# Batch-axis attention: weighing the values by matmuls over blocks of 16 sequences x 8 tokens

## The edit

The weighing becomes 16 groups of 8 tokens (v), two groups to a strip. The values are projected token group by token group, so that the 128 partitions are 16 sequences x 8 tokens, and kept with zero pads between heads. Softmax keeps its probabilities as 16 keys x 8 tokens per slot; each pair is copied out to all 16 keys (GpSimd), transposed by TensorE and kept by ScalarE with the same partitions. For each strip eight transfers within SBUF write, one per token r, the partitions of token r into the columns of token r of a zero-filled block; three blocks take turns, two over the products' buffers and one over the later home of the merged latent weights. 32 matmuls per strip, in four groups of 32 output partitions, weigh all 16 queries of 8 tokens at once, and ScalarE stores the result with the v bias. Output projection and norm follow once all strips are done, in natural order and with two sets of norm buffers. The merged weights are fetched once the seventh strip is weighed.

```diff
@@ -131,8 +131,8 @@
     CHAIN = 4
-    def __init__(self, nc, ctx, tag, keep, turned_psum, place=lambda b: b, addend=None):
-        self.place, self.addend = place, addend
+    def __init__(self, nc, ctx, tag, keep, turned_psum, place=lambda b: b, addend=None, count=B):
+        self.place, self.addend, self.count = place, addend, count
@@ -782,9 +782,11 @@
         self.merged = (to_keys_dram, to_out_dram)
     def open_merged(self, ctx):
-        sb = lambda name, shape: ctx.enter_context(self.nc.sbuf_tensor(f"mla_{name}", shape, F32))
-        self.to_keys, self.to_out = sb("to_keys", [P, DH, self.H, self.DC]), sb("to_out", [P, self.H // 2, D])
-        return [(self.to_keys[:], self.merged[0]), (self.to_out[:], self.merged[1])]
+        size = DH * self.H * self.DC
+        self.merged_home = ctx.enter_context(self.nc.sbuf_tensor("mla_merged_home", [P, 2 * size], F32))
+        self.to_keys = self.merged_home[:, 0:size].rearrange("p (c h d) -> p c h d", c=DH, h=self.H)
+        self.to_out = self.merged_home[:, size:2 * size].rearrange("p (k d) -> p k d", d=D)
+        self.merged_loads = [(self.to_keys, self.merged[0]), (self.to_out, self.merged[1])]
@@ -840,56 +842,79 @@
     MASKED = -10000.0
     PAIRS, SLOT, TI = L // 2, inputs.SLOT, 16
     NT = T // SLOT
-    PB, WB = 6, 4
-    BOTH_FOLDED = 8
-    PAIR_ORDER = (0, 1, 2, 3, 4, 5, 7, 6)
+    PB, EB = 4, 3
+    R = 8
+    STRIPS = T // TI
+    VG = T // R
     slots = lambda i: min(2 * i + 3, L)
-    place = lambda n: L - 1 - n
+    TAILED = sum(slots(i) < L for i in range(PAIRS))
...
         sem = lambda name: new_semaphore(nc, keep, f"bat_{name}")
...
-        q, k, v = sb("q", [P, DH, L, T]), sb("k", [P, DH, L, T]), sb("v", [P, DH, L, T])
...
+        q, k = sb("q", [P, DH, L, T]), sb("k", [P, DH, L, T])
         prod = sb("prod", [P, PB, L, T])
-        probs = sb("probs", [P, PAIRS, 2, L, TI])
...
+        probs = sb("probs", [P, PAIRS, 2, 2, L, R])
+        turned = sb("turned", [P, STRIPS, 2 * H, L])
+        values = sb("values", [P, VG, H // 2, 3, HD])
...
         q_bias = sb("q_bias", [P, DH])
-        weighted = [t[:, c] for t in (q, k) for c in range(DH)]
...
+        att = q
+        flat_prod = prod[:].rearrange("p u l t -> p (u l t)")
+        BLOCK = R * 2 * H * L
+        blocks = [latent.merged_home[:], flat_prod[:, 0:BLOCK], flat_prod[:, BLOCK:2 * BLOCK]]
+        by_lane = [t.rearrange("p (r x l) -> p r x l", r=R, x=2 * H) for t in blocks]
         wide_ps = ps("wide_ps", [P, NT, 512])
-        scores = ps("scores", [P, 2, 2, L, TI])
...
-        out_ps, normT = out_norm_ps[:, 0, 0:D], out_norm_ps[:, 1, 0:D]
+        scores = ps("scores", [P, 2, 2, 2, L, R])
+        out_ps = scores[:].rearrange("p u a v m r -> p u (a v m r)")[:, :, 0:D]
+        turned_ps = ps("turned_ps", [P, 2, 512])
...
-        norm = Norm(nc, ctx, "ba_n", keep, normT, place=place)
...
+        block_loaded = [sem(f"block_loaded{n}") for n in range(EB)]
...
+        norms = [Norm(nc, ctx, f"ba_n{k}", keep, turned_ps[:, k, 0:D], place=lambda n, k=k: 2 * n + k, count=L // 2) for k in range(2)]
         QUARTERS = T * L // 512
-        PROJECTIONS = [(name, g, c) for g in range(QUARTERS) for name in "qk" for c in range(DH)] + [("v", g, c) for g in range(QUARTERS) for c in range(DH)]
...
+        PROJECTIONS = [(name, g, c) for g in range(QUARTERS) for name in "qk" for c in range(DH)]
+        QK = len(PROJECTIONS)
+        pairs_of = lambda i: probs[:, i].rearrange("p a v m r -> p (a v) m r")
         has_keys = lambda i: (2 * i // (L // QUARTERS) + 1) * 2 * DH
...
         def _(sp):
-            fetch(sp, merged_loads, merged)
+            sp.wait_ge(turn_kept, PAIRS)
+            for s in range(STRIPS):
+                if s < 2:
+                    sp.wait_ge(blocks_clear, s + 1)
+                elif s == 2:
+                    sp.wait_ge(last_block_clear, 1)
+                need(sp, weighed, s - EB + 1)
+                for r in range(R):
+                    sp.dma_start(by_lane[s % EB][r::R, r], turned[r::R, s]).then_inc(block_loaded[s % EB], 16)
+            sp.wait_ge(weighed, STRIPS - 1)
+            fetch(sp, latent.merged_loads, merged)
         @block.gpsimd
         def _(pool):
+            nc.gpsimd.memset(values[:, :, :, 1, :], 0.0).then_inc(pads_clear, 1)
+            nc.gpsimd.memset(blocks[0], 0.0).then_inc(blocks_clear, 1)
+            for i in range(TAILED):
+                n = slots(i)
+                pool.wait_ge(probs_ready, i + 1)
+                nc.gpsimd.tensor_copy(pairs_of(i)[:, :, n:L, :], pairs_of(i)[:, :, n - 1, :].unsqueeze(2).to_broadcast([P, 4, L - n, R])).then_inc(tail_ready, 1)
+            pool.wait_ge(summed, 4 * PAIRS - 2)
+            nc.gpsimd.memset(blocks[1], 0.0).then_inc(blocks_clear, 1)
             for n in range(L):
-                norm.gpsimd(pool, n)
+                norms[n % 2].gpsimd(pool, n // 2)
         @block.tensor
         def _(pe):
-            column = {"q": 0, "k": D, "v": 2 * D}
+            column = {"q": 0, "k": D}
             def project(first, last):
                 for j in range(first, last):
@@ -900,133 +925,167 @@
                         ins = nc.tensor.matmul(wide_ps[:, j % NT, :], w_qkv[:, i, lo:lo + P], keep["xT"][:, i, g * 512:(g + 1) * 512], start=(i == 0), stop=(i == DH - 1))
                     ins.then_inc(proj_ready, 1)
-            def sum_products(j):
-                i = PAIR_ORDER[j]
-                need(pe, shifted, j - 1)
+            def project_values(first, last):
+                for g in range(first, last):
+                    j = QK + g
+                    need(pe, proj_copied, j + 1 - NT)
+                    for i in range(DH):
+                        ins = nc.tensor.matmul(wide_ps[:, j % NT, 0:D], keep["xT"][:, i, g::VG], w_qkv[:, i, 2 * D:3 * D], start=(i == 0), stop=(i == DH - 1))
+                    ins.then_inc(proj_ready, 1)
+            def sum_products(i):
+                need(pe, shifted, i - 1)
                 for a in range(2):
                     l = 2 * i + a
...
                                 t = tg * SLOT + th * TI
-                                ins = nc.tensor.matmul(scores[tg * SLOT:(tg + 1) * SLOT, j % 2, a, 0:l + 1, :], gather[:, c, th, :], prod[:, u % PB, 0:l + 1, t:t + TI],
+                                ins = nc.tensor.matmul(scores[tg * SLOT:(tg + 1) * SLOT, i % 2, a, :, 0:l + 1, :], gather[:, c, th, :],
+                                                       prod[:, u % PB, 0:l + 1, t:t + TI].rearrange("p m (v r) -> p v m r", r=R),
                                                        start=(c == 0 and th == 0), stop=(c == DH - 1 and th == 1), skip_group_check=True)
                         ins.then_inc(summed, 1)
-            def spread_probs(u, side):
...
-            def add_up(u):
...
+            def turn(i):
+                if slots(i) < L:
+                    pe.wait_ge(tail_ready, i + 1)
+                else:
+                    pe.wait_ge(probs_ready, i + 1)
+                need(pe, turn_kept, i - 1)
+                for a in range(2):
+                    for th in range(2):
+                        at = (2 * a + th) * P
+                        ins = nc.tensor.transpose(turned_ps[:, i % 2, at:at + P], probs[:, i, a, th].rearrange("p m r -> p (m r)"), keep["ident"][:])
+                ins.then_inc(turn_ready, 1)
+            def weigh(s):
+                n = s % EB
+                pe.wait_ge(block_loaded[n], 16 * R * (s // EB + 1))
+                need(pe, att_kept, s + 1 - NT)
+                for c in range(DH):
+                    for th in range(2):
+                        g, half = 2 * s + th, (2 * c + th) * R * L
+                        for e in range(2):
+                            for j in range(NT):
+                                h = (H // DH) * c + 2 * j + e
+                                padded = values[:, g, h // 2, :, :].rearrange("p s d -> p (s d)")[:, e * HD:e * HD + SLOT]
+                                ins = nc.tensor.matmul(wide_ps[j * SLOT:(j + 1) * SLOT, s % NT, half:half + R * L], padded, by_lane[n][:, :, th * H + h, :],
+                                                       start=(e == 0), stop=(e == 1), skip_group_check=True)
+                ins.then_inc(weighed, 1)
             def out(n):
-                pe.wait_ge(attT_copied, n + 1)
-                need(pe, norm.var_ready, n)
+                need(pe, norms[n % 2].var_ready, n // 2)
                 for c in range(DH):
-                    ins = nc.tensor.matmul(out_ps, attT[:, n % 2, c * T:(c + 1) * T], w_out[:, c, :], start=(c == 0), stop=(c == DH - 1))
+                    ins = nc.tensor.matmul(out_ps[:, n % 2, :], att[:, c, n, :], w_out[:, c, :], start=(c == 0), stop=(c == DH - 1))
...
             project(qk(0), qk(1))
...
+            for i in range(6):
+                project(qk(1) + 2 * i, qk(1) + 2 * (i + 1))
+                sum_products(i)
+                if i >= 3:
+                    turn(i - 3)
```

(200 more changed lines are left out.)

54 lines of the change are left out of this document (5 added, 49 removed).

## The computation

```python
def _L1_attn_ref(query, q_proj, q_bias, k_proj, k_bias, v_proj, v_bias, out_proj, out_bias):
    H = 16
    L, N, E = query.shape          # 16 sequences, 128 tokens, 256 features
    ...
    q = split_heads(query @ q_proj.T + q_bias) * scale
    k = split_heads(query @ k_proj.T + k_bias)
    v = split_heads(query @ v_proj.T + v_bias)
    scores = jnp.einsum('nhld,nhkd->nhlk', q, k)
    causal = jnp.tril(jnp.ones((L, L), dtype=bool))
    scores = jnp.where(causal, scores, jnp.float32(-10000.0))
    attn = jax.nn.softmax(scores, axis=-1)
    ctx = jnp.einsum('nhlk,nhkd->nhld', attn, v)
    ctx = ctx.transpose(2, 0, 1, 3).reshape(L, N, h * d)
    return ctx @ out_proj.T + out_bias
...
    x = _layernorm(x + _L1_attn_ref(x, ...), axis=-1)
```

## Where the time went without the edit

| | before |
|---|---|
| time, median of 3 runs | 1338.5 us (1333.3 to 1339.5) |
| span of the profiled execution | 1342.8 us |
| PE busy | 1216.3 us (91%) |
| DVE busy | 963.7 us (72%) |
| ACT busy | 548.1 us (41%) |
| POOL busy | 247.9 us (18%) |
| stage of the change, start to end | 724.0 to 917.5 us |
| of it 811 to 865 us: PE, DVE busy, granted clock | 49.85, 47.74 us, 0.94 |
| of it 865 to 905 us | 37.41, 30.87 us, 1.00 |
| of it 905 to 917.5 us | 9.75, 6.79 us, 1.00 |

### One profiled run, no edit

One profiled execution on the slowest core, in us unless ns is written; L12 is line 12 of the kernel. 1 busy time (PEld: TensorE's weight loads), 2 busy tenths in 40 slices (PEclk: granted clock), 3 DMA queues, 4 the chain that ended last, 5 costly groups with the idle time before them and its releaser, 6 DMA issues. The chain is left out here.

```text
span 1342.8 us, 24716 instructions
## 1 busy us (share of the span) xinstructions
PE 1216.3 (91%) x9191; PEld 787.9 (59%) x9206; DVE 963.7 (72%) x2211; ACT 548.1 (41%) x1473; POOL 247.9 (18%) x327
## 2 busy tenths in 40 slices
PE   9799999899988989798999989997999999789965
PEld 3677888677753333345555447776777777434432
DVE  1799987689977878668984999874447787853325
ACT  4111112445525667564452210014777777332212
POOL 4000000122210111304331000111000000136751
PEclk9899989899988999999999979999999999989997
DMA  7011222200002232070001000004800000459556
GB/s 234 21 41 47 76 56 91 54 2 2 2 1 93 73 113 81 25 145 1 1 1 63 1 1 1 1 1 152 240 17 17 24 21 16 118 157 265 105 106 262
DMA packets 82339, 91.71 MB, mean 68 GB/s; under 512 B 25232, under 2 KB 65702, under 8 KB 81958
## 3 DMA queue, kind: packets, MB, share of 16 engines
q1 hardware_dynamic: 73820, 77.16, 19.6%
q0 software_dynamic: 6272, 9.25, 3.8%
q10 hardware_dynamic: 2128, 3.71, 0.8%
HBM read 68.26 MB, written 21.84 MB: 67 GB/s over the span
## 5 line engine op out<-in xcount | busy, mean ns | idle before, releaser
L401 DVE TENSOR_REDUCE gqa_x_slots<-gqa_scores 128x8 f32<-128x1024 f32 x64 | 78.4, 1226 | 29.6 <-PE gqa_scores L288 20.6
L1527 DVE TENSOR_REDUCE mla_neg_max<-mla_scores 128x8 f32<-128x1024 f32 x32 | 39.2, 1225 | 75.3 <-PE mla_scores L1392 49.7
L1474 ACT ACTIVATE mla_probs<-mla_scores,mla_neg_max 128x128 f32<-128x128 f32 x256 | 90.3, 390 | 0.0
L358 ACT ACTIVATE gqa_expT<-gqa_scoresT 128x1024 f32<-128x1024 f32 x64 | 65.6, 1025 | 48.6 <-PE gqa_scoresT L309 48.6
L309 PE MATMUL gqa_scoresT<-gqa_x_slotsT,gqa_keys 32*128 32x512 f32 x256 | 72.9, 641 | 10.4 <-issue 5.4
L2209 PE MATMUL ttt_z_ps<-ttt_prod,ident 128*128 128x256 f32 x288 | 74.0, 417 | 9.0 <-DVE ttt_prod L2285 9.0
L288 PE MATMUL gqa_scores<-gqa_keys_bd,xT 32*128 32x512 f32 x256 | 72.4, 661 | 2.7 <-DVE gqa_x_slots L401 1.4
L2209 PEld LDWEIGHTS ttt_z_ps<-ttt_prod,ident 128*128 128x128 f32 x288 | 57.5, 207 | 23.2 <-DVE ttt_prod L2285 15.1
L1382 PE MATMUL mla_q_ps<-xT,mla_to_keys 128*128 128x128 f32 x512 | 62.7, 276 | 1.5 <-PEq L63 1.5
L2216 PE MATMUL ttt_w_ps<-ttt_prod,ttt_neg_ident 128*128 128x144 f32 x448 | 58.9, 291 | 4.9 <-DVE ttt_prod L2318 4.9
L2216 PEld LDWEIGHTS ttt_w_ps<-ttt_prod,ttt_neg_ident 128*128 128x128 f32 x448 | 58.3, 195 | 6.0 <-DVE ttt_prod L2318 5.3
(11 more groups left out here) (458 smaller groups left out, 2841.7 us busy)
## 6 DMA issues: line engine op xcount, KB each, us to landing
moe_w_gu<-in_moe_w_gu SPq DMA_DIRECT2D x24, 384.0 KB, 6.0
gqa_keys_bd<-in_gqa_keys_bd SPq DMA_DIRECT2D x16, 512.0 KB, 3.4
moe_w_dn<-in_moe_w_down SPq DMA_DIRECT2D x24, 192.0 KB, 7.1
moe_sums<-moe_zeros SPq DMA_DIRECT2D x2, 2176.0 KB, 11.6
xT<-in_x_feat SPq DMA_DIRECT2D x4, 512.0 KB, 6.8
ttt_k_by_head<-ttt_k_feat SPq DMA_DIRECT2D x8, 256.0 KB, 4.3
ttt_k_seq<-ttt_k_by_head SPq DMA_DIRECT2D x4, 512.0 KB, 5.7
x_tok<-in_mla_woT SPq DMA_DIRECT2D x8, 256.0 KB, 3.1
```

The lines of the kernel that those rows point to most:

```text
L358: nc.scalar.activation(expT[:, k % 2, 2 * u:2 * u + 2, :], scoresT[:], ACT.Exp, scale=HD ** -0.5).then_inc(exp_ready, 1)
L401: nc.vector.tensor_reduce(x_slots[:, b % 2, :, c * NJ + 2 * half:c * NJ + 2 * half + 2, HD].rearrange("p g j -> p j g"), scores[:, of].rea ...
L1474: ins = nc.scalar.activation(probs[:, k % NB, e, i, :], scores[:, k % 2, e, i, :], ACT.Exp, bias=neg_max[:, k % 2, e, i:i + 1], accum_out= ...
```

## Expected

TensorE and VectorE together bound the old second phase. First transfer about 801 us, weighing to near 836, output and norms to near 869: some 48 us earlier, so 1291 us, between 1276 and 1314.

## On the chip

New time over old: 0.973, so faster.

| | before | after |
|---|---|---|
| time, median | 1336.66 us (4 runs) | 1302.76 us (1290.21 to 1305.01, 4 runs) |
| ratio | 1 | 0.973 (0.9685 to 0.9776) |
| profiled execution: time, span | span 1342.8 us | 1305.01, 1303.2 us |
| first projection matmul | 724.3 us | 721.0 us |
| first weighing (before) or first transfer (after) | 794.6 us | 797.1 us |

The kernel is faster by 33.9 us by the medians. In the profiled executions the stage, from its first matmul to the next stage's first issue, shrank from 193.7 to 156.9 us, so by 36.8 us; of the 39.6 us between the spans, 3.3 us lay ahead of the stage, in code that did not change, and behind it the changed kernel took 0.5 us more. These are windows of the changed kernel's stage: the first phase, the lead of the first transfer, the weighing, output and norms.

The account below looks back on a forecast made before the run.

Parts of the forecast that it names:

- Both engines bound the old phase: Old second phase, 122.9 us: TensorE and VectorE, both over 90% busy at its start, bound it; the change removes three steps.
- The first phase ends a little later: End of first phase: last pair's division now precedes the first transfer, put 6 to 7 us after 794.6, about 801 us.
- A strip costs TensorE 2.2 us: Weighing: a strip's 32 matmuls, 64 records, cost 2.2 us, from score matmuls taking 1.1 us for 32 records.
- The issue queue paces the strips: Weighing: one queue's issues, not TensorE, set the pace; eight transfers take 3.8 us per strip against TensorE's 2.2 us.
- The size of an issue: Weighing's transfers: issues follow each other every 0.47 us, so 64 take 30 us.
- The clock falls when TensorE waits: Weighing and output, less grave but likelier risk: half clock costs 7 us more, then some 15 us more; 1313 us.
- Output and norms take 33 us, as the second set of norm buffers hides GpSimd's root: After weighing: about 1.8 us of VectorE per sequence, 29 us for 16, plus 3 us for first matmul and drain.
- The merged weights land under the norms: End of the stage: the merged weights' transfers land while the norms run; no separate size was given.
- The rival by which the kernel would have been slower, 1.3 us per issue: Weighing's on-chip transfers: each takes the queue 1.3 us instead of 0.47, adding 53 us: 1344 us; slower given 0.04.

## Looking back

### Why the forecast of 1291 us was right in mechanism and 12 us too low

The main cause of the gain is that the weighing left VectorE and most of it TensorE. Before, both were over 80% busy for the second phase of 123.4 us (TensorE 112.0, VectorE 100.8 us), handing over to each other. With most of the additions on VectorE left out (15.6 us of its work) the phase was 9.1 us shorter, in part because TensorE's clock stayed up; with half of TensorE's spreading left out (9.7 us of its work in the phase) it was 4.0 us shorter. So neither engine alone held the phase, and the change takes work from both. Now the same part of the stage is 49.5 us of weighing and 31.3 us of output and norms, 80.8 us in all, in which TensorE is busy for 47.9 us and VectorE for 26.6; and the first phase grew from 70.3 to 76.1 us: 42.6 less and 5.8 more make the 36.8 us by which the stage shrank. The measured time fell from 1336.66 to 1302.76 us (ratio 0.973, 0.9685 to 0.9776).

The forecast had the stage 48 us shorter. It was 14.5 us too low in the weighing, and about 2.5 us too high in the first phase and the norms together.

- **Both engines bound the old phase.** Borne out by the two cuts just told: neither was worth its own length.
- **The first phase ends a little later.** The forecast put the first transfer 6 to 7 us after the point at which the weighing had begun before. It came 5.8 us after it, counted from the stage's start, with the last pair's division, transposes and copies ahead of it.
- **A strip costs TensorE 2.2 us.** It took 1.95 us at full clock and 3.6 us at the lower one. Records overlap across its four column groups: at full clock 64 records of 273 ns (median) pass in 1.95 us.
- **The issue queue paces the strips.** Right. Issues stood end to end while TensorE waited; with half of them on a second queue the kernel took 1282.76 us, 20 us less, and with only 24 of the 64 transfers made 1282.85 us. Once transfers no longer held it up, TensorE weighed a strip every 1.75 us, so its lowered clock was not the pace. The Trainium skill's page "Perfetto Trace Analysis", section "What "DMA-bound" means", describes this state, an issuing engine's track solid with transfer slices, and its section "DMA Optimizations" says that balancing over the issuing engines may then help; the two-queue run agrees.
- **The size of an issue: here the forecast failed.** The step was "64 x 0.47 = 30 us", with the spacing read from large weight loads from memory. The transfers within SBUF took 0.59 us per issue (median), single ones up to 1.7 us, and followed each other every 0.68 us on average: 43.7 us. That is 13.7 of the 14.5 us by which the weighing exceeded the forecast's 35 us; the rest is the last strip at the low clock (1.4 us more), less a landing quicker than thought. It is no matter of bytes: at half of them, in as many packets, the median was 589 ns again and all 64 took 42.6 us. Nor is it peculiar to transfers within SBUF: the trace of the kernel before already held eight 32 KB loads from memory whose issues took 0.60 us (median), so the dearer price could have been read there. What in the form of a transfer costs the extra 0.16 us over the 0.43 us of the weight loads, and where the long ones come from, stays open. The row of the 32 KB loads (min/median/max in ns):

```profile
L716 SPq DMA_DIRECT2D x_tok<-in_mla_krT x8: 580/597/599, 38.0 to 188.7; - x8
```

- **The clock falls when TensorE waits.** Named as a loss of 22 us, 7 in the weighing and 15 in the norms, outside the sum. It did fall, to a mean of 0.74 of the full 2.4 GHz between 802 and 843 us with TensorE busy for 21.8 of 41 us, but cost about 1.7 us, since only the last strip was on the path. In the stretch of output and norms, with TensorE busy for 21.4 of 31.3 us, it was 0.97, so the 15 us did not come. With the waits before the last five strips taken away, it was back at 1.00 for four of them. The Trainium skill's page "TensorE: Matmul & The Clock Gate", section "What's actually happening", has the clock follow how busy TensorE has been; the stretches agree.
- **Output and norms take 33 us, as the second set of norm buffers hides GpSimd's root.** It took 31.3 us. The forecast's 1.8 us per sequence was rounded up: its own rows give 1.96 - 0.67 + 0.41 = 1.70 us, which is what was measured. With a single set, a sequence took 2.41 us and the stretch 41.7 us. The second set is worth 10.4 us in the traces, though the measured times (1307.49 against 1302.76 us) cannot tell it from their scatter by themselves.
- **The merged weights land under the norms.** They were issued from 840.8 us on and landed 5.1 and 8.3 us after their issues, long before the stage's end at 877.9.

The rival by which the kernel would have been slower, 1.3 us per issue, was right in kind and not in size: the issue was dearer than read, but by 0.2 us and not by 0.8.

### What to carry to other kernels

Where two engines hand over to each other at near full load, price a change by what it takes from both; here a cut on one engine returned 4.0 of 9.7 us or 9.1 of 15.6 us. When many small transfers replace compute, count them, and price the issue by the transfers in the trace that come nearest in size and form, or by the whole range of issues there, not by the cheapest row. Where issues stand end to end while the engines behind them wait, spread them over a second queue, which here was worth 20 us beside the 34 us of the change itself. Work that leaves an overlap, like the norms here, may need its own double buffers, or its small waits add up once per sequence.

### What the runs showed of the hardware

- An issue had a price that bytes did not move: 589 ns (median) for 32 KB and for 16 KB within SBUF, in about 2000 packets both times; 0.43 us for 192 to 384 KB loads from memory, and 0.60 us for 32 KB loads from memory. Two queues that issued at once had medians of 0.60 and 0.61 us for the blocks in the products' buffers, so they hardly slowed each other.
- Transfers of 16 partitions x 2 KB within SBUF landed 1.9 us after their issue (median), at 48 GB/s over the stretch of issues (797 to 841 us) from one queue and 77 GB/s (784.8 to 813 us) from two.
- The same 64 matmul records took 1.95 us at the full clock, 3.6 us at the lower, and 1.75 us per strip at the full clock when strips followed without a wait.
- In the old second phase the granted clock was 0.71 over the first 16.4 us with TensorE busy for 15.0 of them, behind a wait of TensorE of 4.5 us; with VectorE's additions cut, TensorE's same work of the phase took 106.5 instead of 112.0 us, at a clock of 0.96 instead of 0.93.
